# Reordered text stage and expert stage: paired image lifts between convolution taps, expert units across group ends, shorter gate chain

### What does this kernel compute?

```python
h = x @ fc0_w + fc0_b                          # image lift: 3 -> 64 channels, 16 images of 64 x 64
for l in range(4):                             # four spectral layers (untouched by the change)
    h = gelu(batchnorm(spectral(h) + pointwise(h)))
tokens_image = gelu(h @ fc1_w + fc1_b) @ fc2_w + fc2_b

onehot = one_hot(bytes, 64)                    # 8 sequences of 512 bytes
g = gelu(conv7(onehot)); g = gelu(conv5(g)); ctx = sigmoid(conv3(g))
amps = emb[bytes] * ctx * ...                  # the kernel folds sigmoid(lp[..., 2]) in here too
field = einsum("bsp,bsd->bpd", basis_total(positions, bytes), amps)

h = concat(tokens_image, field)                # 64 features a token; 36 tiles of 128 tokens in the kernel
h = h + scan_attention(layernorm(h))
u = layernorm(h)
p = softmax(relu(u @ rw1 + rb1) @ rw2 + rb2)   # router, 6 experts
w, i = top_k(p, 2); w = softmax(w)
e = relu(relu(u @ ew1 + eb1) @ ew2 + eb2) @ ew3 + eb3
h = h + sum(w * e[i])
```

### What does the change do?

In the text stage: the image is loaded as a 128-row array (each quarter of the images in its own 32 rows, 26 of them zeros), and a lift is now a pair of products on two row groups into two banks; one such pair stands after every second tap of the first convolution, and the context products of an earlier pair of sequences stand between taps; the first convolution has four output buffers (`g1`) where it had two, and runs a pair ahead. The amplitudes' multiply moves from VectorE to GpSimd. Behind the scan: units follow one another across group ends, the roots (`deviation`) stand inside a group's evictions, the router's first product is taken group by group, and the gate chain is written with ranks instead of running masks, most of it ahead of the softmax.

```diff
-            ids(0)
-            ids(1)
+            def image(i):
+
+                sp.dma_start(xin[:, 1024 * i:1024 * (i + 1)], xs[:, 1024 * i:1024 * (i + 1)]).then_inc(x_in[i], 16)
+
+            for b in range(4):
+                ids(b)
             image(0)
+            ids(4)
             image(1)
-            for b in range(2, 6):
-                ids(b)
+            ids(5)
             image(2)
             ids(6)
+            image(3)
             ids(7)
-            image(3)
             sp.dma_start(cst[:, :], cmain).then_inc(const_in, 16)
+            sp.wait_ge(tact, 2)
...
             pool.wait_ge(tvec, 1)
-            G = nc.gpsimd.tensor_tensor
+            pool.wait_ge(tact, 3)
+            G(tv[:, 3], tv[:, 4], tv[:, 11], ALU.mult).then_inc(amp_ready, 1)
+            pool.wait_ge(amp_ready, 1)
+            G(amps[:, :, :], amps[:, :, :], bc(tv[:, 3], D), ALU.mult).then_inc(amp_ready, 1)
+            pool.wait_ge(amp_ready, 2)
...
-            dve.wait_ge(tact, 3)
-            link(V.tensor_tensor(amp, cxs, tv[:, 11], ALU.mult))
-            link(V.tensor_tensor(amps[:, :, :], embt[:, :, 0:D], bc(amp, D), ALU.mult))
-            V.tensor_copy(tv[:, 9], amp).then_inc(tvec, 1)
+            V.tensor_copy(tv[:, 11], lp[2])
+            V.tensor_copy(amps[:, :, :], embt[:, :, 0:D]).then_inc(tvec, 1)
+            dve.wait_ge(tvec, 1)
...
+            mx, key, m2, em2, sm, rs = (gs[:, k] for k in range(6))
+            rank = c("rank").unsqueeze(1).to_broadcast([P, TILES, E])
             link(V.tensor_reduce(mx, lg, axis=AX_X, op=ALU.max))
             V.tensor_tensor(lg, lg, bc(mx, E), ALU.subtract).then_inc(gate, 1)
-            dve.wait_ge(gate_act, 1)
+            dve.wait_ge(gate, 1)
+            k1, s1, d2, k2, s2 = (gv[:, k] for k in range(5))
+            link(V.scalar_tensor_tensor(out=k1, in0=lg, scalar=0.0, in1=rank, op0=ALU.is_equal, op1=ALU.mult))
+            link(V.tensor_reduce(key, k1, axis=AX_X, op=ALU.max))
+            link(V.tensor_tensor(s1, k1, bc(key, E), ALU.is_equal))
+            link(V.scalar_tensor_tensor(out=d2, in0=s1, scalar=-3.0e38, in1=lg, op0=ALU.mult, op1=ALU.add))
+            V.tensor_reduce(m2, d2, axis=AX_X, op=ALU.max).then_inc(gate, 1)
+            dve.wait_ge(gate, 2)
+            link(V.tensor_tensor(k2, d2, bc(m2, E), ALU.is_equal))
+            link(V.tensor_tensor(k2, k2, rank, ALU.mult))
+            link(V.tensor_reduce(key, k2, axis=AX_X, op=ALU.max))
+            V.tensor_tensor(s2, k2, bc(key, E), ALU.is_equal)
+            dve.wait_ge(gate_act, 2)
             link(V.reduce_sum(sm, pr, AX_X))
             link(V.reciprocal(rs, sm))
-            link(V.tensor_tensor(pr, pr, bc(rs, E), ALU.mult))
-
-            cur = pr
-            for rank in range(2):
-                top = (p1, p2)[rank]
-                eq, sel, nxt = gv[:, 3 * rank], gv[:, 3 * rank + 1], gv[:, 3 * rank + 2]
-                link(V.tensor_reduce(top, cur, axis=AX_X, op=ALU.max))
-                link(V.tensor_tensor(eq, cur, bc(top, E), ALU.is_equal))
-                link(V.memset(seen, 0.0))
-                for e in range(E):
-                    link(V.tensor_tensor(sel[:, :, e], eq[:, :, e], seen, ALU.is_gt))
-                    if e < E - 1:
-                        link(V.tensor_tensor(seen, seen, eq[:, :, e], ALU.max))
-                if rank == 0:
-
-                    link(V.scalar_tensor_tensor(out=nxt, in0=sel, scalar=-4.0, in1=cur, op0=ALU.mult, op1=ALU.add))
-                    cur = nxt
-            V.tensor_tensor(gs[:, 6], p2, p1, ALU.subtract).then_inc(gate, 1)
-            dve.wait_ge(gate_act, 2)
+            V.scalar_tensor_tensor(out=gs[:, 6], in0=em2, scalar=1.0, in1=rs, op0=ALU.subtract, op1=ALU.mult).then_inc(gate, 1)
+            dve.wait_ge(gate_act, 3)
...
+            gelu1(0)
+            gelu1(1)
             for q in range(BP):
                 for i in range(2):
-                    act.wait_ge(conv1_mm, 2 * q + i + 1)
-                    if q:
-                        act.wait_ge(conv2_mm, q)
-                    A(g1[i][:, 2:2 + S], banks[i][:, :], ACT.Gelu, bias=c("cb1")).then_inc(conv1_act, 1)
-                for n in range(8 * q, 8 * q + 4):
-                    lift(n)
+                    for n in range(8 * q + 4 * i, 8 * q + 4 * i + 4):
+                        lift(n)
+                    if q < BP - 1:
+                        gelu1(2 * q + 2 + i)
...
             deviation(ST)
-            features(4)
-            relu1(0)
-            relu1(1)
-            deviation(0)
-            relu2(0)
-            relu1(2)
-            relu2(1)
-            relu2(2)
-            for ch in range(4):
-                u = EP * (ch + 1)
-                features(ch)
-                if ch == 3:
-                    for h in range(2):
-                        act.wait_ge(rh_mm, 1)
-                        A(rh[h], banks[h][:, :], ACT.Relu, bias=c("rb1")).then_inc(rh_act, 1)
-                    for h in range(2):
-                        act.wait_ge(rh_mm, 2)
-                        A(rh[2][0:32, 256 * h:256 * h + 256], banks[2 + h][0:32, 0:256], ACT.Relu, bias=c("rb1", slice(0, 32))
-                          ).then_inc(rh_act, 1)
+            for g in range(5):
+                u = EP * g
+                features((4, 0, 1, 2, 3)[g])
                 relu1(u)
+                if g >= 2:
+                    relu2(u - 1)
+                if g == 4:
+                    router(0)
+                    router(1)
                 relu1(u + 1)
+                if g == 4:
+                    router_image(0)
+                    router_image(1)
                 relu2(u)
-                if ch < 3:
-                    deviation(ch + 1)
-                else:
-                    act.wait_ge(gate, 1)
-                    A(pr, lg, ACT.Exp).then_inc(gate_act, 1)
+                if g == 1:
+                    deviation(1)
                 relu1(u + 2)
+                if g == 0:
+                    deviation(0)
+                elif 1 < g < 4:
+                    deviation(g)
                 relu2(u + 1)
-                relu2(u + 2)
+                if g == 0:
+                    relu2(u + 2)
+            act.wait_ge(gate, 1)
+            A(pr, lg, ACT.Exp).then_inc(gate_act, 1)
             act.wait_ge(gate, 2)
+            A(gs[:, 3], gs[:, 2], ACT.Exp).then_inc(gate_act, 1)
+            relu2(NU - 1)
+            act.wait_ge(gate, 3)
             A(gs[:, 7], gs[:, 6], ACT.Exp).then_inc(gate_act, 1)
...
+            def lift(j):
+
+                xg = j // 2
+                pe.wait_ge(x_in[xg // 2], 16)
                 for i in range(2):
+                    bp = 2 * (j % 2) + i
+                    rows = slice(32 * bp, 32 * bp + 32)
+                    if j:
+                        pe.wait_ge(fc0_act, 2 * j - 1 + i)
+                    mm(banks[4 + i][:, :], c("fc0", rows), xin[rows, 512 * xg:512 * (xg + 1)],
+                       start=True, stop=True).then_inc(fc0_mm, 1)
+
+            def conv1(b):
+
+                i = b % 2
+                pe.wait_ge(onehot, b + 1)
+                if b >= 2:
+                    pe.wait_ge(conv1_act, b - 1)
+                for t in range(4):
+                    ins = mm(banks[i][:, :], c("cw1", lo=128 * t, n=128), oh[i][:, 2 * t:2 * t + S],
+                             start=(t == 0), stop=(t == 3))
+                    if t == 3:
+                        ins.then_inc(conv1_mm, 1)
+                    if b >= 4 and t % 2 == 0:
+                        context(b // 2 - 2, 2 * i + t // 2)
+                    if b >= 2 and t % 2 == 1:
+                        lift(2 * (b - 2) + t // 2)
+                if b >= 1:
+                    pe.wait_ge(emb_out, b)
+                for st in range(ST):
+                    ins = mm(banks[6][:, 68 * st:68 * (st + 1)], oh[i][0:64, 3 + P * st:3 + P * (st + 1)],
+                             c("emb", slice(0, 64)), start=True, stop=True)
+                ins.then_inc(emb_mm, 1)
+
+            def conv2(q):
 
                 pe.wait_ge(conv1_act, 2 * q + 2)
                 if q >= 2:
                     pe.wait_ge(conv2_act, q - 1)
                 for t in range(5):
                     for i in range(2):
+                        ins = mm(banks[2 + q % 2][64 * i:64 * i + 64, :], c("cw2", lo=64 * t, n=64),
+                                 g1[(2 * q + i) % 4][:, t:t + S], start=(t == 0), stop=(t == 4))
+                    if t == 4:
+                        ins.then_inc(conv2_mm, 1)
+                    elif q == BP - 1:
+                        context(q - 1, t)
+                        lift(ST * q + t)
+
...
+            conv1(0)
+            conv1(1)
+            for q in range(BP):
+                if q < BP - 1:
+                    conv1(2 * q + 2)
+                    conv1(2 * q + 3)
+                conv2(q)
+            for st in range(ST):
+                context(BP - 1, st)
...
-            def experts(g):
-                u = EP * g
```

(258 more changed lines are left out.)

### What did one profiled run look like?

The page is one execution under the profiler, slowest core; times in us unless marked ns, Lnnn a source line. Parts: engine busy times, 40 slices in busy tenths (PEclk is TensorE's granted clock), DMA queues, the critical chain, the costliest instruction groups (busy, mean ns, idle before and its releaser), DMA issues.

```text
span 1223.0 us, 27314 instructions
## 1 busy us (share of the span) xinstructions
PE 1022.1 (84%) x10510; PEld 625.7 (51%) x10510; DVE 736.2 (60%) x1159; ACT 678.6 (55%) x906; POOL 174.1 (14%) x171
## 2 busy tenths in 40 slices
PE   7999989978598989858997958799786798976597
PEld 3444668643357844445864425697443223442276
DVE  2001668757685856866684876586576464553368
ACT  2222255667784657786566778655777953026510
POOL 1000002211201311210131220022114200000022
PEclk9777898889798889979888988977997899879889
DMA  2000656750045664014684203567200001100001
GB/s 76 21 17 1 200 147 220 227 193 3 10 105 174 234 175 155 1 33 117 211 266 145 83 0 82 154 207 217 56 1 34 1 3 37 35 1 1 1 9 31
DMA packets 46023, 112.62 MB, mean 92 GB/s; under 512 B 10344, under 2 KB 10344, under 8 KB 45864
## 3 DMA queue, kind: packets, MB, share of 16 engines
q1 hardware_dynamic: 36224, 92.81, 24.2%
q10 hardware_dynamic: 9216, 16.78, 5.6%
q0 software_dynamic: 448, 1.19, 0.3%
HBM read 73.80 MB, written 1.18 MB: 61 GB/s over the span
## 4 chain that ended last, share of the span: by engine, by line
PE 55%; issue 21%; DVE 10%; ACT 6%; POOL 4%; DMA 2%; DVEq 1%; POOLq 0%; ACTq 0%; SPq 0%
PE bank L1222 10%; PE bank L1207 6%; PE bank L1249 4%; PE bank L1174 4%; PE bank L1110 3%; PE bank L1184 3%; PE bank L1558 2%; PE bank L1099 2%; DVE eb L554 2%; PE bank L1384 2%; PE bank L1128 2%; DMA abuf<-stage 2%; POOL basis L404 2%; POOL eb L402 2%; PE bank L1138 2%
## 5 line engine op out<-in xcount | busy, mean ns | idle before, releaser
L1291 PE MATMUL bank<-cst,abuf 128*128 128x256 f32 x512 | 132.9, 402 | 21.7 <-ACT hbuf L966 11.2
L1222 PE MATMUL bank<-big 128*64 128x16 f32 x4096 | 141.4, 216 | 7.0 <-issue 7.0
L1222 PEld LDWEIGHTS bank<-big 128*64 128x64 f32 x4096 | 138.1, 148 | 17.7 <-issue 17.6
L601 DVE BATCH_NORM_STATS2 stats<-hbuf 128x6 f32<-128x512 f32 x128 | 85.1, 688 | 94.6 <-ACT hbuf L966 91.4
L1291 PEld LDWEIGHTS bank<-cst,abuf 128*128 128x128 f32 x512 | 93.7, 194 | 86.5 <-issue 46.5
L542 DVE TENSOR_SCALAR rb<-xd,tv 128x512 f32<-128x512 f32 x128 | 106.8, 876 | 17.1 <-DVE xd L536 12.8
L893 ACT ACTIVATE eb<-xd,tv 128x512 f32<-128x512 f32 x128 | 85.5, 716 | 50.1 <-POOL basis L404 41.2
L398 POOL TENSOR_TENSOR basis<-eb 128x512 f32<-128x512 f32 x32 | 41.5, 1296 | 498.5 <-DVE eb L554 444.3
L1207 PE MATMUL bank<-cst,abuf 128*64 128x64 f32 x2048 | 81.2, 250 | 15.3 <-DMA abuf<-stage 15.1
L904 ACT ACTIVATE rb<-rb 128x1024 f32<-128x1024 f32 x64 | 67.7, 1058 | 42.0 <-DVE rb L547 30.9
L554 DVE SCALAR_TENSOR_TENSOR eb<-eb,tv,rb 128x512 f32<-128x512 f32 x128 | 89.7, 742 | 0.0
(11 more groups left out here) (270 smaller groups left out, 1524.9 us busy)
## 6 DMA issues: line engine op xcount, KB each, us to landing
big<-wspec SPq DMA_DIRECT2D x128, 512.0 KB, 5.6
abuf<-stage SPq DMA_DIRECT2D x64, 256.0 KB, 3.5
abuf<-big ACTq DMA_DIRECT2D x64, 256.0 KB, 4.3
abuf<-toks SPq DMA_DIRECT2D x8, 256.0 KB, 3.5
abuf<-big SPq DMA_DIRECT2D x8, 256.0 KB, 3.3
posb<-pos SPq DMA_DIRECT2D x4, 256.0 KB, 3.6
posb<-pos POOLq DMA_DIRECT2D x4, 256.0 KB, 7.2
out<-tok SPq DMA_DIRECT2D x32, 32.0 KB, 1.6
```

The lines of the kernel that those rows point to most:

```text
L601: V.bn_stats(stats[:, q, :], hbuf[:, q % BP, 512 * (q // BP):512 * (q // BP + 1)]).then_inc(o_stats, 1)
L1222: ins = mm(banks[p % 2][64 * i:64 * i + 64, :].rearrange("p (b k r) -> p k b r", b=B, r=2)[:, kx], wring[:, n % NW, 512 * i + C * k:512 * ...
L1291: ins = mm(banks[OB[(2 * pair + hh) % NO]][:, 256 * h:256 * (h + 1)], abuf[:, 2 * xg + h, P * (2 * jj + hh):P * (2 * jj + hh + 1)], c("idf ...
```

### How fast was the old version?

| what | value |
|---|---|
| time, median of 3 runs | 1220.06 us (1212.07 to 1220.8) |
| the profiled execution's own time | 1224.72 us |
| its span in the profile | 1223.0 us |
| TensorE (PE) busy | 1022.1 us, 84% |
| VectorE (DVE) busy | 736.2 us, 60% |
| ScalarE (ACT) busy | 678.6 us, 55% |
| GpSimd (POOL) busy | 174.1 us, 14% |
| granted TensorE clock, mean | 0.876 of full |
| chain of waits, by engine | PE 55%, issue 21%, DVE 10%, ACT 6%, POOL 4%, DMA 2% |

### What did the forecast say?

TensorE's own work was taken to bound the text stage, queue order and waits at group ends the part behind the scan; about 24 plus about 20 us, 44 to 45, took 1220 to 1175 us, range 1158 to 1194.

### Did it help?

New time over old: 0.9531, so faster.

| | before | after |
|---|---|---|
| median | 1220.43 us (1212.07 to 1225.35, 4 runs) | 1159.48 us (1155.39 to 1164.7, 4 runs) |
| ratio | 1 | 0.9531, 95% interval 0.9481 to 0.9580 |
| the profiled execution's own time, and its span | 1224.72, 1223.0 us | 1155.39, 1153.7 us |
| PE, DVE, ACT, POOL busy | 84, 60, 55, 14% | 85, 63, 58, 15% |
| granted TensorE clock, mean | 0.876 | 0.904 |

The change made the kernel 4.7% faster, 61 us by the medians and 51 to 63 us by the interval. The two profiled executions lie far apart in their ranges (1224.72 is near the top of its own, 1155.39 the lowest of its own), and their spans differ by 69.3 us, more than the medians.

A forecast was written before the change was run, and what follows sets the result against it.

The forecast's parts named there:

- 24 us forecast: Text stage: paired lifts save 13 us and spread contexts about 11, together about 24 us, all on the path.
- lift pairs save 13 us: Text stage: 32 lifts taking 31 us become 16 side-by-side pairs at about 1.1 us, 18 us, minus 13.
- 11 us for contexts and clock together: Text stage: contexts between wide products hide some weight loads and lose less clock, saving about 11 us.
- The forecast's own sum: Text stage, contexts and clock: 4 times (2.8 + 1 to 2) us, of which about 11 was counted.
- a denser TensorE granted less clock: Text stage: half clock for much of it outweighs both gains, about 1240 us; slower by over 1% had chance 0.02.
- 20 us were forecast: Behind the scan: units ending earlier and a shorter gates' wait sum to about 20 us.
- 15 to 20 for the units across group ends: Behind the scan: if ScalarE's 35 us of evictions become the limit with some 20 us of bubbles, units end 15 to 20 us earlier.
- some 4 for the gates: Behind the scan: TensorE's 8.26 us wait for the gates falls to some 4, with a shorter chain beside the last evictions.
- The layers and the scan were forecast as unchanged: Between text stage and the part behind the scan: the four layers and the scan keep their time.
- The amplitudes' multiply on GpSimd: The amplitude multiply leaving VectorE gains 1 us at most, since layer 1's first stores then queue behind weights.

### Why was the prediction right, and where its sizes were off?

The prediction was 1175 us with a range from 1158 to 1194; measured were 1159.48. Direction and range held, the range by 1.5 us only; the gain is 61 us by the medians where 45 were forecast. By the profiles each part of the sum was too small, most of all the text stage (24 us forecast, 34.7 measured).

**The main cause.** The text stage at the kernel's start is half of the gain in the profiles (34.7 of 69.3 us): it ends at 95.2 us where it ended at 129.9. Its larger part, up to 25 us, is TensorE's clock. In the kernel before the granted clock was 0.81 of full in this stage, though TensorE was busy 123 of 130 us; after the change it is 1.00. With the image lifts and the context products put back into blocks (nothing else undone, the lifts still in pairs) the stage ended at 125.5 us, the clock was 0.80, and the kernel took 1189.7 us. With the lifts between the taps but on one row group instead of two side by side it took 1206.7 us (ratio to the kernel before 0.9845), at clock 0.71 in the stage; with those same serial lifts reaching over all 128 rows, with zero weights in the added ones, it took 1167.4 us (ratio 0.9616) at clock 1.00. So what brought the clock down were stretches in which TensorE was busy, but with lifts on few rows or with context products of two columns in a block, and the change removed them, by pairing the lifts and by putting nearly every narrow product beside wide ones. The rest of the stage's gain is the work that the paired lifts save.

**The forecast that lift pairs save 13 us** (two on separate row groups in 1.1 us): right as work. A pair took 1.06 us, the lifts fell from 31 to 17 us, and serial lifts over all rows at full clock cost 9.9 us more than pairs. The Trainium skill says in "TensorE: Matmul & The Clock Gate", Part 3, that products on separate row groups run at the same time; the trace agrees, with 1.06 us a pair against 1.72 to 1.82 us for two over all rows.

**The forecast of 11 us for contexts and clock together** is the term that was mis-sized: contexts, first and second convolution gave 9.7, 7 and 6.2 us, 23 in all, less some 2 us of new waits. The forecast's own sum, 4 rounds of 2.8 us for slow taps and 1 to 2 us for contexts, comes to 15 to 19 us; it was cut to 11 without a reason. The step that failed was to read half clock only where it had been looked for, at the four taps behind a context block. The contexts themselves ran at half clock (5.06 us in a block, 2.84 for the last block at full clock), and so did the first taps of each second convolution, behind the first four lifts. The second convolution's taps, before and after:

```profile
53.48 6.17 PE L1128 MATMUL bank<-abuf 128*64 128x512 f32 x20
```

```profile
32.63 4.51 PE L1150 MATMUL bank<-abuf 128*64 128x512 f32 x20
```

The clock of the stage, 0.81 over 130 us, was known from the trace of before and bounds the clock's share at 25 us.

**The rival named, a denser TensorE granted less clock,** did not come: with paired and spread lifts the clock rose from 0.81 to 1.00. The serial lifts show that half clock under a fully busy TensorE was a real danger, though: with the two lifts of a pair on the same rows the stage took 144.7 us in the profile, 36 us more than their longer work explains, and the kernel about 28 us more by the ratios than with full rows. The Trainium skill, in "TensorE: Matmul & The Clock Gate", Part 1, has the clock depend on how busy TensorE has been, and warns of idle gaps. Here the fullest stage by busy time (130.7 of 132.1 us) had the lowest clock, so busy time alone doesn't tell the clock: with the same serial lifts over all rows it was 1.00, at 91.1 of 92.5 us busy.

**Behind the scan, 20 us were forecast** (15 to 20 for the units across group ends, some 4 for the gates) and 22.6 measured, but split otherwise. Units: 10.2 us, from 71.2 to 61.0 us between the first carried product and the last logits. Half clock stood for 17.1 us of that stretch before and for none of it in the profiles of the changed kernel and its six variants, so up to 8.5 of the 10.2 us may be clock as well; no run undid the unit order, so order and clock were not told apart there, and the forecast's reason (fewer waits at group ends) is not shown. Gates: 12.4 us. With the old chain of 42 operations put back into the new order, where the new one has 21, the kernel took 1168.1 us and the stretch from logits to gates 16.0 instead of 8.5 us, so 7.5 us are the chain. The other 5 us are VectorE's wait for the exponential, which had stood in ScalarE's queue behind evictions (7.64 us idle before, 2.66 with the new order). The forecast took only TensorE's idle time, 8.26 us, as what a shorter chain could give; but TensorE had still had a unit to do in that stretch, and this work now lies ahead of the logits.

**The layers and the scan were forecast as unchanged;** the two profiles differ by 11.3 us there (942.5 and 931.2 us). The six variants lie between 930.3 and 938.5 us with no edit in that part, so some 8 us of spread are plain; whether the rest is a gain stays open, with one profile of before. The amplitudes' multiply on GpSimd, forecast at 1 us at most, was not run by itself.

### What carries over to other kernels?

Read the granted clock stage by stage beside the busy time: a stage at 95% busy and 0.8 clock has up to a fifth of its time to give, and a search for waits won't find it. Put products that use few rows or few columns between wide ones, and pair those of few rows on separate rows. Here neither was enough alone: spread but not paired the stage had clock 0.71, paired but in blocks 0.77 to 0.80. Where pairing can't be done, letting a thin product reach over all rows with zero weights may pay by itself (here about 28 us by the ratios). And when one chain waits for another engine's small step, look at what stands before that step in its queue, then move whatever of the chain doesn't need it ahead of it.

### What did the runs show of the hardware?

- The clock fell to its half level (1.2 GHz) while TensorE was busy without a gap: for all of a 16 us window in which taps of 128 rows, lifts of 32 rows and contexts of two columns took turns. The profile of the serial lifts over that window has TensorE at 16.00 of 16.00 us and clock 0.50:

```profile
90.00:106.00 16.00, 16.00 (x29) 6.87 (x29) 0.00 (x0) 3.33 (x5) 0.00 (x0) 0.50 0.00 0
```

- With the lifts over all 128 rows a window of like work has the same 16.00 us busy at full clock, although 96 of the 128 rows of each lift's weights are zeros:

```profile
60.00:76.00 16.00, 16.00 (x63) 7.97 (x60) 0.44 (x1) 4.15 (x7) 0.00 (x0) 1.00 0.01 2
```

- Executions of one program differ in the clock they are granted: the serial lifts gave 1188.0 to 1213.3 us over ten executions, at 0.876 to 0.897 of full over the whole span; the full-row ones 1162.3 to 1173.3 us over four, at 0.906 to 0.915. In which stage it differed is not shown, with one profile of each.
